# Cross-attention and feed-forward block on one core: small vectors in one transfer, first loads in another order, transposes of the identity in TensorE's first waits, new tables for the first batches

## The chip, the cores and the metric

The kernel runs on one core of a Trainium2 chip. The metric is the device time of one execution in microseconds (us). Three executions of the kernel before took 399.66, 400.51 and 401.6 us, median 400.51. The work of the core is done by TensorE (PE, with its weight loads as PEld), VectorE (DVE), ScalarE (ACT), GpSimd (POOL), and by 16 DMA engines that take their transfers from SyncE's queue (SP).

## The reference

Sixteen batches of 256 tokens with 256 channels go through one block: layer norm, cross-attention to 120 context rows with 16 heads of 16 channels and a temperature per head, residual sum, layer norm, and a gated feed-forward part with integer weights, residual sum.

```python
def block(x, ctx):                      # x (16, 256, 256), ctx (16, 120, 256), float32
    Q = layernorm(x) @ Wq.T + bq;  K = ctx @ Wk.T + bk;  V = ctx @ Wv.T + bv      # 16 heads of 16
    scores = Q @ K.T * 16 ** -0.5 / temperature                                   # per head
    x = x + (softmax(scores) @ V) @ Wo.T + bo
    n = layernorm(x)
    h = silu(n @ (w_gate / 127).T) * (n @ (w_up / 127).T)                         # 768 hidden
    return x + h @ (w_down / 127).T
```

## The kernel before, in words

Everything stays on the core: the weights are loaded once, and then 16 batches go through a software pipeline. Each engine has a list of numbered steps (`LENGTH` says how many), and a table written out by hand (`SLOTS`) says at which step of an engine each piece of each batch stands. `START` does the same for what happens once: weights, constants, first loads. An engine works through its list strictly in order and waits at a semaphore where an operand isn't there yet. So what stands behind a waiting instruction waits too, SP's transfers included.

Float32 operands are split in a high part and what is left of it, and products are sums of three such parts. Of one batch `n` the pieces are, in the order in which they depend on each other:

- `load x`, `stats1` and `var1` (DVE L666, L673), the reciprocal root in four small operations on POOL (`rsqrt`, L485 to L490), `norm1` (ACT L560), then four transposes on PE (`normT1`, L847), their high part on ACT (L537) and low part on DVE (L653).
- `q`: twelve products on PE (L828). The result is split in three bf16 parts: the first on ACT (`q hi`, L548), the rest on DVE (`q rest`, L660), the middle part on ACT (L554) and the last on POOL (`q third`, L500). There is one buffer for the three, so `q hi` of the next batch waits until SP has copied the parts of this one (six transfers into `qs`, L421).
- `k`: the same for two batches at once, from `ctx` (high part on ACT L611, low part on POOL L513, products L820), into `ks`.
- `A`: eight groups of score products (PE L938), each reduced to a maximum by DVE (L739). The negated maximum is transposed (L854), split (ACT L590, DVE L653) and copied by SP into two more rows of `qs` (L449).
- `B`: the scores once more (PE L948), now transposed and with the maximum subtracted, since `ks` has two rows of ones beside it; ACT takes exponentials (L575), `pv` is the product with V (PE L964).
- `attQ`, `attT`, `wo`, the second norm, `gateup` (PE L835, 768 hidden in six pieces with ACT and DVE between), `down`, and the store.

Before the first batch the weights are split: `wk`, `wq`, `wv`, `wo` on DVE (L628, L630). `wq` and `bq` are scaled by the temperature first (L635 to L646). The integer weights are converted on ACT (L532) and their low parts taken on DVE (L692). PE squares these low parts (L919), since they are zero for weights that fit, and a flag read from the result lets PE skip products later.

Three rows of buffers `ks` get their ones from DVE at its step 0 (L724), and `v_one` its ones at step 11 (L708). The small vectors (`bk`, the temperature as a row and as a column, `bv`, `bq`, `bo`) are six transfers of their own.

Of the kernel before, what the change touches and what calls it, by code (L numbers as in the profile page):

```python
# [8 lines left out]
I32 = mybir.dt.int32  # L9
# [4 lines left out]
P = 128  # L14
RING = 3
# [7 lines left out]
    ("k", 0): 3, ("normT1", 0): 1, ("q", 0): 1, ("v", 0): 0, ("shift", 0): 2, ("attQ", 0): 3, ("attQ", 1): 1, ("attT", 0): 3, ("wo", 0): 0,  # L23
# [12 lines left out]
LENGTH = {"PE": 576, "ACT": 507, "DVE": 611, "POOL": 161, "SP": 184}  # L36
# [4 lines left out]
    "squares": "5 6 8 9 10 16",  # L41
    "sum": "25",
    "read": "32",
    "int hi": "4 7 8",
    "ones rows": "0",
    "weight k": "1",
    "weight q": "7",
    "weight v": "10",
    "v ones": "11",
    "weight o": "13",  # L50
    "int lo": "15 16 20",
    "tell": "34",
    "told": "37",
    "load wk": "0",
    "load bk": "5",
    "load temp": "6",
    "load tempc": "8",
    "load bq": "9",
    "load bv": "7",
    "load wq": "10",  # L60
    "load wv": "11",
    "load wo": "12",
    "load wg": "13 14",
    "load wu": "15 16",
    "load wd": "17 18",
    "load bo": "43",
# [134 lines left out]
def steps(engine, step):  # L201

    for i in range(LENGTH[engine]):
        step(i)


def build(nc, x, ctx, wqT, bq, wkT, bk, wvT, bv, woT, bo, temp, tempc, wgT, wuT, wdT, out):
    NB, NQ, C = x.shape
    NKV = ctx.shape[2]
    H = temp.shape[0]  # L210
# [799 lines left out]
```

## Time and profile before

| | us |
|---|---|
| median of 3 runs | 400.51 |
| the profiled execution | 400.38 |
| its span | 398.2 |
| PE busy | 364.7 (92%) |
| DVE busy | 299.2 (75%) |
| ACT busy | 254.3 (64%) |
| POOL busy | 161.5 (41%) |

The profiled execution takes 400.38 us, 2.2 us more than its span, and lies 0.13 us under the median of the runs. A busy share is a mean over stages with different limits. The page also cuts the span in 40 slices of some 10 us each; a digit there is a share in tenths, for an engine's busy time or for the clock granted to TensorE. The chain of waits follows the end back to what released each step. A timeline lists instructions in order of time.

### The profile page before, as it was taken

The page shows a single profiled execution, that of the slowest core. Times are in us where ns is not written, and L with a number is a line of the kernel's source. Part 1 is how long each engine was busy: PE and PEld are TensorE (multiplying, and loading weights), DVE is VectorE, ACT ScalarE, POOL GpSimd, SP SyncE. Part 2 cuts the span into 40 slices and gives each one's busy share as a digit, 9 for nine tenths or more (in the row PEclk, how much of TensorE's full clock was granted, in tenths as well). Part 3 has the DMA queues.
Part 4 walks back from the last instruction along what each step waited for, and adds up shares of the span by engine and source line. Part 5 has one row for each costly group of instructions (what it writes and reads, how often), then busy time and mean ns, then how long its engine had stood idle before and what let it go on. Part 6 is the DMA issues. An engine that isn't in the chain of part 4 may idle for free.

```text
span 398.2 us, 9797 instructions
## 1 busy us (share of the span) xinstructions
PE 364.7 (92%) x3398; PEld 328.3 (82%) x3398; DVE 299.2 (75%) x734; ACT 254.3 (64%) x564; POOL 161.5 (41%) x282
## 2 busy tenths in 40 slices
PE   1566888999999999999999999999999999999985
PEld 1466866798999889999899898989889998887974
DVE  7783686787888769788788888787886788746753
ACT  1452376768577776766777687676766666676442
POOL 2264133355532653424526272635632241533322
PEclk9976599999999999999999999999999999999997
DMA  6944685993914281655726592748541440110000
GB/s 170 320 81 93 97 148 118 182 141 71 188 31 94 28 151 15 79 68 152 154 53 91 103 147 65 129 69 153 106 93 50 72 99 5 37 48 2 28 29 26
DMA packets 61748, 37.68 MB, mean 95 GB/s; under 512 B 34048, under 2 KB 61184, under 8 KB 61696
## 3 DMA queue, kind: packets, MB, share of 16 engines
q1 hardware_dynamic: 61696, 36.99, 48.2%
q8 instruction: 32, 0.52, 0.6%
q14 instruction: 20, 0.16, 0.2%
HBM read 14.04 MB, written 4.19 MB: 46 GB/s over the span
## 4 chain that ended last, share of the span: by engine, by line
PE 68%; DVE 8%; issue 6%; DMA 6%; POOL 5%; SPq 3%; ACT 3%; DVEq 0%; ACTq 0%; POOLq 0%
PE ps_w L835 30%; PE ps_w L828 9%; PE ps_b L948 6%; PE ps_o L964 6%; PE ps_a L938 5%; PE ps_w L847 4%; PE ps_w L820 4%; PE ps_w L868 3%; DMA ctx_raw<-ctx 2%; SPq L421 2%; DMA qs<-q 1%; DMA x_res<-x 1%; DVE ks L724 1%; DMA qs<-shiftT 1%; POOL q L500 1%
## 5 line engine op out<-in xcount | busy, mean ns | idle before, releaser
L495 POOL TENSOR_TENSOR hidT<-hid,hidT 128x256 fp32r<-128x256 f32 x80 | 58.4, 738 | 117.1 <-ACT hidT L568 116.9
L835 PE MATMUL ps_w<-xn2T,wg 128*128 128x256 f32 x384 | 101.3, 298 | 0.9 <-DVE k_rest L660 0.5
L835 PE MATMUL ps_w<-xn2T,wu 128*128 128x256 f32 x384 | 95.0, 281 | 0.0
L575 ACT ACTIVATE probs<-ps_b 120x512 f32<-120x512 f32 x128 | 76.0, 594 | 29.3 <-PE ps_b L948 28.9
L739 DVE TENSOR_REDUCE negmax<-ps_a 128x4 f32<-128x480 f32 x128 | 80.9, 650 | 12.7 <-PE ps_a L938 12.4
L835 PEld LDWEIGHTS ps_w<-xn2T,wg 128*128 128x128 f32 x384 | 72.4, 189 | 2.0 <-DVE k_rest L660 0.7
L835 PEld LDWEIGHTS ps_w<-xn2T,wu 128*128 128x128 f32 x384 | 72.5, 189 | 0.0
L835 PE MATMUL ps_w<-wd,hidT 128*128 128x256 f32 x384 | 55.5, 293 | 3.4 <-POOL hidT L495 2.3
L835 PEld LDWEIGHTS ps_w<-wd,hidT 128*128 128x128 f32 x384 | 48.6, 191 | 6.0 <-POOL hidT L495 2.9
L585 ACT ACTIVATE tanh_g<-ps_w 128x256 f32<-128x256 f32 x96 | 36.4, 381 | 26.0 <-PE ps_w L835 25.0
L948 PE MATMUL ps_b<-qs,ks 98*120 98x256 bf16 x256 | 50.3, 277 | 2.0 <-ACT probs L575 1.2
L796 DVE SCALAR_TENSOR_TENSOR hid<-tanh_g,ps_w 128x256 f32<-128x256 f32 x96 | 39.1, 413 | 17.4 <-ACT tanh_g L585 9.2
L938 PE MATMUL ps_a<-ks,qs 96*128 96x120 bf16 x512 | 45.9, 223 | 5.8 <-DMA ks<-k 3.6
L568 ACT ACTIVATE hidT<-hid 128x256 fp32r<-128x256 f32 x96 | 38.3, 415 | 18.2 <-DVE hid L800 17.5
L938 PEld LDWEIGHTS ps_a<-ks,qs 96*128 96x128 bf16 x512 | 32.1, 100 | 13.3 <-issue 5.7
L800 DVE TENSOR_TENSOR hid<-hid,ps_w 128x256 f32<-128x256 f32 x96 | 37.9, 413 | 1.1
L500 POOL TENSOR_TENSOR q<-q_rest,q 128x512 bf16<-128x512 f32 x16 | 20.2, 1262 | 39.7 <-ACT q L554 39.7
L948 PEld LDWEIGHTS ps_b<-qs,ks 98*120 98x120 bf16 x256 | 27.7, 133 | 9.6 <-ACT probs L575 5.5
L964 PE MATMUL ps_o<-probs,v_one 120*32 120x256 f32 x512 | 34.3, 385 | 0.0
L828 PE MATMUL ps_w<-xn1T,wq 128*128 128x256 f32 x192 | 29.3, 306 | 2.9 <-DVE xn1T L653 2.9
L828 PEld LDWEIGHTS ps_w<-xn1T,wq 128*128 128x128 f32 x192 | 26.3, 206 | 4.0 <-DVE xn1T L653 3.7
L828 PE MATMUL ps_w<-wo,attT 128*128 128x256 f32 x192 | 26.2, 286 | 0.0
(93 smaller groups left out, 593.4 us busy)
## 6 DMA issues: line engine op xcount, KB each, us to landing
qs<-q SPq DMA_DIRECT2D x96, 128.0 KB, 4.2
ks<-k SPq DMA_DIRECT2D x96, 60.0 KB, 2.9
x_tok<-x SPq DMA_DIRECT2D x16, 256.0 KB, 4.6
x_res<-x SPq DMA_DIRECT2D x16, 256.0 KB, 4.5
out<-y SPq DMA_DIRECT2D x16, 256.0 KB, 2.5
ctx_raw<-ctx SPq DMA_DIRECT2D x16, 120.0 KB, 3.6
y<-wgT SPq DMA_DIRECT2D x2, 384.0 KB, 7.0
x<-wuT SPq DMA_DIRECT2D x2, 384.0 KB, 7.7
```

Source lines behind the costliest of these rows:

```text
L495: nc.gpsimd.tensor_tensor(hidT[:, 1, f], hid[:, f % 2], hidT[:, 0, f].bitcast(F32), ALU.subtract).then_inc(hid_lo, 1)
L568: nc.scalar.activation(hidT[:, 0, f], hid[:, f % 2], ACT.Copy).then_inc(hi["hid"], 1)
L575: nc.scalar.activation(probs[0:NKV, e % PROBS], ps_b[0:NKV], ACT.Exp).then_inc(exp_done, 1)
L585: nc.scalar.activation(tanh_g[:, f % 2], bank_of("gateup", f)[:, 0:NQ], ACT.Tanh, scale=DEQ / 2).then_inc(tanh_done, 1)
L739: nc.vector.tensor_reduce(negmax[:, n % RING, qt, h0:h0 + AG], ps_a[ga % 2][:, 0:AG * NKV].rearrange("p (h k) -> p h k", h=AG), AX.X, ALU. ...
L796: nc.vector.scalar_tensor_tensor(hid[:, f % 2], tanh_g[:, f % 2], 1.0, ps[:, 0:NQ], ALU.add, ALU.mult).then_inc(gated_done, 1)
L800: nc.vector.tensor_tensor(hid[:, f % 2], hid[:, f % 2], ps[:, NQ:2 * NQ], ALU.mult).then_inc(emptied["gateup"], 1)
L828: last = nc.tensor.matmul(dst, lhsT, rhs, start=(k == 0 and one is sums[0]), stop=(k == len(one) - 1), skip_group_check=True)
L835: last = nc.tensor.matmul(dst, lhsT, rhs, start=(start and k == 0), stop=(stop and k == len(terms) - 1), skip_group_check=True)
L938: last = nc.tensor.matmul(ps_a[ga % 2][:, k * NKV:(k + 1) * NKV], qs[n % RING][0:KS_ROWS, h0 + k, qt * P:(qt + 1) * P], ks[n % RING][0:KS_ ...
L948: last = nc.tensor.matmul(ps_b[0:NKV, k * NQ:(k + 1) * NQ], ks[n % RING][:, gb * HG + k], qs[n % RING][:, gb * HG + k], start=True, stop=True)
L964: last = nc.tensor.matmul(ps_o[k % HQ * VW:(k % HQ + 1) * VW, k // HQ], v_one[n % RING][:, h], probs[0:NKV, count(n, GROUPS, h // HG) % PR ...
```

## The change

The six small vectors become one array of 128 x 534 words that is put together on the host, and one transfer (`load small`). SP's first loads stand in another order: `x` comes first, and `wv` and `wo` come later. The ones of `ks` are written as 32-bit words that hold two bf16 ones each, in three pieces at three steps, and PE waits for the piece of its batch. `v ones` moves to DVE's step 0. In `rsqrt` the first two operations swap. At 16 steps PE transposes the identity four times into `ps_b`, which nothing reads. The steps of the first eight or so batches are new on all engines; later ones keep their order.

```diff
-LENGTH = {"PE": 576, "ACT": 507, "DVE": 611, "POOL": 161, "SP": 184}
+LENGTH = {"PE": 592, "ACT": 507, "DVE": 613, "POOL": 161, "SP": 179}
 START = {
+    "warm": "0 1 2 3 4 5 6 8 11 12 35 36 37 40 41 43",
-    "ones rows": "0",
+    "ones row": "3 20 54",
-    "weight o": "13",
+    "weight o": "19",
-    "load wo": "12",
+    "load wo": "17",
...
 SLOTS = {
-    "q": "2 7 26 48 73 106 144 181 216 249 285 320 356 391 431 466",
+    "q": "10 16 34 63 91 122 161 195 232 265 301 336 372 407 447 482",
...
+    TWO_ONES = 0x3F803F80
...
+        smalls = sb("smalls", [P, 3 * CC + H + 2 * C])
+        edges = [0, CC, 2 * CC, 3 * CC, 3 * CC + H, 3 * CC + H + C, 3 * CC + H + 2 * C]
+        bk_col, bq_col, temp_col, temp_row, bv_row, bo_row = (smalls[:, a:b] for a, b in zip(edges, edges[1:]))
...
+                if i in start("load small"):
+                    sp.dma_start(smalls[:], small).then_inc(small_in, 16)
...
+                nc.gpsimd.tensor_tensor(vareps[:, which], meanvar[:, which, :, 1], eps_col[:], ALU.add).then_inc(eps_sem, 1)
                 nc.gpsimd.tensor_tensor(minus_mean[:, which], zero_col[:], meanvar[:, which, :, 0], ALU.subtract)
-                nc.gpsimd.tensor_tensor(vareps[:, which], meanvar[:, which, :, 1], eps_col[:], ALU.add).then_inc(eps_sem, 1)
...
-                if i in start("ones rows"):
-                    for r in range(RING):
-                        last = nc.vector.memset(ks[r][KS_ROWS:], 1.0)
-                    last.then_inc(k_ones_set, 1)
+                if i in start("ones row"):
+                    nc.vector.memset(ks[start("ones row").index(i)][KS_ROWS:].bitcast(I32), TWO_ONES).then_inc(k_ones_set, 1)
...
+                if i in start("warm"):
+                    for k in range(4):
+                        nc.tensor.transpose(ps_b[:, k * P:(k + 1) * P], ident[:], ident[:])
...
-                    if gb == 0 and n == 0:
-                        pe.wait_ge(k_ones_set, 1)
+                    if gb == 0 and n < RING:
+                        pe.wait_ge(k_ones_set, n + 1)
```

SP's queue at the start of the program, before: the weights of `k`, then `ctx`, then three batches of `x`, five small vectors, and the other weights (`y`, `x` and `x_res` are the buffers into which the integer weights go).

```order
L395 DMA probs<-wkT 128x2x256
L407 DMA ctx_raw<-ctx 128x2x120 x2
L412 DMA x_tok<-x 128x2x256 x3
L431 DMA bk_col<-bk 128x2
L433 DMA temp_row<-temp 128x16
L439 DMA bv_row<-bv 128x256
L435 DMA temp_col<-tempc 128x2
L437 DMA bq_col<-bq 128x2
L395 DMA probs<-wqT 128x2x256
L395 DMA probs<-wvT 128x2x256
L395 DMA probs<-woT 128x2x256
L400 DMA y<-wgT 128x768 x2
```

The same place now.

```order
L403 DMA x_tok<-x 128x2x256 x3
L398 DMA ctx_raw<-ctx 128x2x120 x2
L386 DMA probs<-wkT 128x2x256
L422 DMA smalls<-small 128x534
L386 DMA probs<-wqT 128x2x256
L391 DMA y<-wgT 128x768 x2
L391 DMA x<-wuT 128x768 x2
L403 DMA x_tok<-x 128x2x256
L386 DMA probs<-wvT 128x2x256
L391 DMA x_res<-wdT 128x3x256 x2
L412 DMA ks<-k 16x16x120 x3
L412 DMA qs<-q 16x8x512 x3
```

`x` has moved ahead of `wk`, the integer weights ahead of `wv`; the next row of the queue, behind three rows of `q` that wait for `q hi`, is now the load of `wo`.

DVE between the low part of the gate weights and the first maximum, before:

```order
L692 TENSOR_TENSOR wg<-y,wg 128x1536
L692 TENSOR_TENSOR wu<-x,wu 128x1536
L653 TENSOR_TENSOR xn1T<-ps_w,xn1T 128x512
L666 BN_STATS stats<-x_tok 128x6 x2
L779 TENSOR_TENSOR v_one<-ps_w,bv_row 120x16x16
L692 TENSOR_TENSOR wd<-x_res,wd 128x1536
L660 SCALAR_TENSOR_TENSOR q_rest<-ps_w,bq_col,q 128x256 x2
L673 BN_AGGR meanvar<-stats 128x2 x2
L739 TENSOR_REDUCE negmax<-ps_a 128x4 x4
```

The same place now.

```order
L673 TENSOR_TENSOR wg<-y,wg 128x1536
L758 TENSOR_TENSOR v_one<-ps_w,smalls 120x16x16
L634 TENSOR_TENSOR xn1T<-ps_w,xn1T 128x512
L654 BN_AGGR meanvar<-stats 128x2 x2
L609 CAST wo<-probs 128x512
L611 TENSOR_TENSOR wo<-probs,wo 128x512
L704 MEMSET ks 2x960
L673 TENSOR_TENSOR wu<-x,wu 128x1536
L673 TENSOR_TENSOR wd<-x_res,wd 128x1536
L641 SCALAR_TENSOR_TENSOR q_rest<-ps_w,smalls,q 128x256 x2
L718 TENSOR_REDUCE negmax<-ps_a 128x4 x4
```

The split of `wo`, which stood ahead of the gate weights, and one of the three pieces of ones now stand between them and the first maximum.

PE at the start of the program, now (before, the list began with the twelve products of `k`, then the four transposes of `xn`, then the twelve products of `q`):

```order
L904 MATMUL ps_b<-ident 128x128 x28
L826 MATMUL ps_w<-ident,xn 128x128 x4
L904 MATMUL ps_b<-ident 128x128 x4
L799 MATMUL ps_w<-ctxT,wk 128x240 x12
L807 MATMUL ps_w<-xn1T,wq 128x256 x12
L904 MATMUL ps_b<-ident 128x128 x8
```

`xn` has moved ahead of `k`, and 40 transposes of the identity stand around them; 24 more stand ahead of the first `B`. Up to the first gate-up product PE's list holds the same products as before, in another order, and these 64 transposes.

## Rows read from the trace of the kernel before

**Rows 1.** The page's slices: TensorE's granted clock in tenths.

```profile
PEclk9976599999999999999999999999999999999997
```

**Rows 2.** Busy time (instructions) by stretch: PE, PEld, DVE, ACT, POOL; clock, DMA.

```profile
0.00:80.00 80.00, 54.28 (x425) 46.33 (x425) 56.23 (x119) 39.30 (x73) 25.64 (x49) 0.87 0.71 151
80.00:350.00 270.00, 268.97 (x2640) 245.50 (x2639) 215.96 (x548) 191.09 (x435) 121.66 (x209) 1.00 0.50 91
```

**Rows 3.** The chain of waits: start, duration, what.

```profile
3.21 1.66 DVE ks L724
...
107.56 1.55 PE ps_w L820 x12
```

**Rows 4.** Timeline of TensorE: start, duration, instruction [idle before it, releaser].

```profile
8.83 2.89 PE L820 MATMUL ps_w<-ctxT,wk 128*128 128x240 f32 x12 [8.83 <-DVE wk L630]
...
17.71 2.90 PE L828 MATMUL ps_w<-xn1T,wq 128*128 128x256 f32 x12 [2.93 <-DVE xn1T L653]
...
25.32 2.82 PE L919 MATMUL ps_o<-wg 128*128 128x128 f32 x12 [2.20 <-DVE wg L692]
...
36.76 0.96 PE L938 MATMUL ps_a<-ks,qs 96*128 96x120 bf16 x8 [3.62 <-DMA ks<-k]
...
79.92 0.37 PE L835 MATMUL ps_w<-xn2T,wg 128*128 128x256 f32 x1
```

**Rows 5.** Issues on SP's queue, from the timeline.

```profile
0.93 0.43 SPq L395 DMA_DIRECT2D probs<-wkT  x1
...
32.34 3.92 SPq L421 DMA_DIRECT2D ks<-k  x6
```

**Rows 6.** DMA issues of the page: KB each, median us to landing.

```profile
ks<-k SPq DMA_DIRECT2D x96, 60.0 KB, 2.9
...
probs<-wkT SPq DMA_DIRECT2D x1, 256.0 KB, 2.8
...
probs<-woT SPq DMA_DIRECT2D x1, 256.0 KB, 6.9
```

**Rows 7.** Timeline of VectorE.

```profile
8.65 0.74 DVE L666 BATCH_NORM_STATS2 stats<-x_tok 128x6 f32<-128x256 f32 x2
...
13.59 0.22 DVE L635 RECIPROCAL temp_row<-temp_row 128x16 f32<-128x16 f32 x1
...
15.62 0.69 DVE L630 TENSOR_TENSOR wq<-probs,wq 128x512 fp32r<-128x512 f32 x1
...
21.52 0.88 DVE L660 SCALAR_TENSOR_TENSOR q_rest<-ps_w,bq_col,q 128x256 f32<-128x256 f32 x2 [1.27 <-ACT q L548]
...
23.54 1.73 DVE L692 TENSOR_TENSOR wg<-y,wg 128x1536 fp32r<-128x1536 int32 x1
...
37.35 1.22 DVE L739 TENSOR_REDUCE negmax<-ps_a 128x4 f32<-128x480 f32 x2 [0.41 <-PE ps_a L938]
```

**Rows 8.** Timeline of GpSimd.

```profile
1.18 0.29 POOL L473 TENSOR_SCALAR_AFFINE_SELECT ident<-ident 128x128 f32<-128x128 f32 x1 [0.24 <-POOL ident L471]
...
9.76 0.20 POOL L485 TENSOR_TENSOR minus_mean<-zero_col,meanvar 128x2 f32<-128x2 f32 x1 [2.03 <-DVE meanvar L673]
...
10.96 0.20 POOL L490 TENSOR_TENSOR norm_bias<-minus_mean,rstd 128x2 f32<-128x2 f32 x1
...
23.70 1.62 POOL L485 TENSOR_TENSOR minus_mean<-zero_col,meanvar 128x2 f32<-128x2 f32 x1 [8.52 <-DVE meanvar L673]
...
29.04 2.68 POOL L500 TENSOR_TENSOR q<-q_rest,q 128x512 bf16<-128x512 f32 x1
...
37.53 1.16 POOL L500 TENSOR_TENSOR q<-q_rest,q 128x512 bf16<-128x512 f32 x1 [5.81 <-ACT q L554]
```

**Rows 9.** Timeline of ScalarE.

```profile
12.53 1.08 ACT L560 ACTIVATE xn<-x_tok,norm_bias,rstd 128x256 f32<-128x256 f32 x2
...
16.31 1.48 ACT L532 ACTIVATE wg<-y 128x1536 fp32r<-128x1536 int32 x1 [0.89 <-DMA y<-wgT]
...
20.65 0.84 ACT L548 ACTIVATE q<-ps_w,bq_col 128x256 bf16<-128x256 f32 x2 [1.88 <-PE ps_w L828]
```

More of the change, by code:

```diff
@@ L22 @@
 BANKS = {
-    ("k", 0): 3, ("normT1", 0): 1, ("q", 0): 1, ("v", 0): 0, ("shift", 0): 2, ("attQ", 0): 3, ("attQ", 1): 1, ("attT", 0): 3, ("wo", 0): 0,
+    ("normT1", 0): 1, ("q", 0): 1, ("k", 0): 3, ("v", 0): 0, ("shift", 0): 2, ("attQ", 0): 3, ("attQ", 1): 1, ("attT", 0): 3, ("wo", 0): 0,
     ("normT2", 0): 3, ("gateup", 0): 2, ("gateup", 1): 0, ("gateup", 2): 1, ("gateup", 3): 2, ("gateup", 4): 3, ("gateup", 5): 0,
@@ L33 @@
 PAIRED = ("k", "k hi", "k rest", "k mid", "k third", "load ctx", "ctx hi", "ctx lo")
-LENGTH = {"PE": 576, "ACT": 507, "DVE": 611, "POOL": 161, "SP": 184}
+LENGTH = {"PE": 592, "ACT": 507, "DVE": 613, "POOL": 161, "SP": 179}
 JOB_KINDS = ("k", "normT1", "q", "v", "shift", "attQ", "attT", "wo", "normT2", "gateup", "down")
 START = {
[L41 to L44, printed above, removed]
-    "ones rows": "0",
[L46 to L49, printed above, removed]
-    "weight o": "13",
-    "int lo": "15 16 20",
-    "tell": "34",
[L53 to L61, printed above, removed]
-    "load wo": "12",
[L63 to L66, printed above, removed]
+    "warm": "0 1 2 3 4 5 6 8 11 12 35 36 37 40 41 43",
+    "squares": "17 18 21 22 23 27",
+    "sum": "45",
+    "read": "74",
+    "int hi": "3 8 9",
+    "v ones": "0",
+    "ones row": "3 20 54",
+    "weight k": "6",
+    "weight q": "9",
+    "weight v": "11",
+    "int lo": "15 21 22",
+    "weight o": "19",
+    "tell": "34",
+    "told": "42",
+    "load wk": "4",
+    "load small": "5",
+    "load wq": "6",
+    "load wg": "7 8",
+    "load wu": "9 10",
+    "load wd": "13 14",
+    "load wv": "12",
+    "load wo": "17",
 }
 SLOTS = {
[31 rows of a table removed]
[31 rows of a table added]
         "163 167 176 178 186 187 190 196 199 204 207 214 216 220 224 228 234 238 241 246 248 252 256 260 265 269 271 277 279 283 287 291 297 301 304 309 311 "
         "315 319 323 328 332 334 340 343 346 350 353 358 359 365 373 375 376 377 384 386 387 395 402 403 404 406 414 415 418 422 428 429 431 433 437 441 449 "
[6 rows of a table removed]
[6 rows of a table added]
         "263 267 278 281 285 289 295 299 310 313 317 321 326 330 342 344 348 352 363 364 378 379 382 383 393 394 407 408 412 413 420 423 432 434 439 440 444 "
         "446 458 459 465 466 472 475 480 481 485 486 489 490 495 496 498 500 502 504",
[1 row of a table removed]
[1 row of a table added]
         "264 268 270 282 286 290 296 300 303 314 318 322 327 331 333 345 349 354 355 368 369 380 385 389 390 399 400 410 411 416 417 425 426 436 438 442 443 "
[44 rows of a table removed]
[44 rows of a table added]
 }
@@ L204, in steps, with build @@
         step(i)
-def build(nc, x, ctx, wqT, bq, wkT, bk, wvT, bv, woT, bo, temp, tempc, wgT, wuT, wdT, out):
+def build(nc, x, ctx, wqT, wkT, wvT, woT, small, wgT, wuT, wdT, out):
     NB, NQ, C = x.shape
     NKV = ctx.shape[2]
-    H = temp.shape[0]
+    H = C // 16
     D = C // H
@@ L252, in build @@
         wd = sb("wd", [P, 2, FC, C], F32R)
-        temp_row = sb("temp_row", [P, H])
-        temp_col = sb("temp_col", [P, CC])
-        bq_col = sb("bq_col", [P, CC])
-        bk_col = sb("bk_col", [P, CC])
-        bv_row = sb("bv_row", [P, C])
-        bo_row = sb("bo_row", [P, C])
+        smalls = sb("smalls", [P, 3 * CC + H + 2 * C])
+        edges = [0, CC, 2 * CC, 3 * CC, 3 * CC + H, 3 * CC + H + C, 3 * CC + H + 2 * C]
+        bk_col, bq_col, temp_col, temp_row, bv_row, bo_row = (smalls[:, a:b] for a, b in zip(edges, edges[1:]))
         ident = sb("ident", [P, P])
@@ L317, in build @@
         weight_in = {k: sem(f"w{k}_in") for k in "kqvo"}
-        bk_in, temp_in, bv_in, bo_in = sem("bk_in"), sem("temp_in"), sem("bv_in"), sem("bo_in")
+        small_in = sem("small_in")
         gate_in, up_in, down_in = sem("gate_in"), sem("up_in"), sem("down_in")
@@ L390, in _ @@
         def _(sp):
-            def row(v):
-                return v.rearrange("(a n) -> a n", a=1)
             def load_weight(k, w):
@@ L429, in step @@
                         load_integers(k, start(name).index(i))
-                if i in start("load bk"):
-                    sp.dma_start(bk_col[:], bk).then_inc(bk_in, 16)
-                if i in start("load temp"):
-                    sp.dma_start(temp_row[:], temp.rearrange("h a b -> (a b) h").to_broadcast([P, H])).then_inc(temp_in, 16)
-                if i in start("load tempc"):
-                    sp.dma_start(temp_col[:], tempc).then_inc(temp_in, 16)
-                if i in start("load bq"):
-                    sp.dma_start(bq_col[:], bq).then_inc(temp_in, 16)
-                if i in start("load bv"):
-                    sp.dma_start(bv_row[:], row(bv).to_broadcast([P, C])).then_inc(bv_in, 16)
-                if i in start("load bo"):
-                    sp.dma_start(bo_row[:], row(bo).to_broadcast([P, C])).then_inc(bo_in, 16)
+                if i in start("load small"):
+                    sp.dma_start(smalls[:], small).then_inc(small_in, 16)
                 for n, _ in due("load ctx", i):
@@ L516, in step @@
                     if n == 0:
-                        pool.wait_ge(bo_in, 16)
+                        pool.wait_ge(small_in, 16)
                     for t in range(QT):
@@ L544, in highest @@
                 if kind == "k" and n == 0:
-                    act.wait_ge(bk_in, 16)
+                    act.wait_ge(small_in, 16)
                 act.wait_ge(full[kind], job_count(kind, 0, n))
@@ L632, in scale_query_weight @@
             def scale_query_weight():
-                dve.wait_ge(temp_in, 16 * 3)
+                dve.wait_ge(small_in, 16)
                 nc.vector.reciprocal(temp_row[:], temp_row[:])
@@ L775, in step @@
                         dve.wait_ge(v_ones_set, 1)
-                        dve.wait_ge(bv_in, 16)
+                        dve.wait_ge(small_in, 16)
                     at_least(dve, pv_done, count(n - RING, 2, 2))
@@ L968, in _ @@
             steps("PE", step)
-_ORDER = ["x", "ctx", "wqT", "bq", "wkT", "bk", "wvT", "bv", "woT", "bo", "temp", "tempc", "wgT", "wuT", "wdT"]
+_ORDER = ["x", "ctx", "wqT", "wkT", "wvT", "woT", "small", "wgT", "wuT", "wdT"]
 def kernel(**inputs):
@@ L993, in head_order, with all_partitions @@
         return v.reshape(-1, P // d, d, *v.shape[1:]).swapaxes(0, 1).reshape(v.shape)
+    def all_partitions(v):
+        return np.broadcast_to(v.reshape(1, -1), (P, v.size))
+    small = [chunks(a["bk"]), chunks(a["bq"]), chunks(np.repeat(a["temperature"], d)), all_partitions(a["temperature"]),
+             all_partitions(head_order(a["bv"])), all_partitions(a["bo"])]
     data = {
         "x": a["x"], "ctx": a["ctx_1024"].transpose(0, 2, 1),
-        "wqT": by_depth(a["Wq"].T), "bq": chunks(a["bq"]), "wkT": by_depth(a["Wk"].T), "bk": chunks(a["bk"]), "wvT": head_order(a["Wv"]).T, "bv": head_order(a["bv"]),
-        "woT": head_order(a["Wo"].T), "bo": a["bo"], "temp": a["temperature"],
-        "tempc": chunks(np.repeat(a["temperature"], d)),
+        "wqT": by_depth(a["Wq"].T), "wkT": by_depth(a["Wk"].T), "wvT": head_order(a["Wv"]).T, "woT": head_order(a["Wo"].T),
+        "small": np.concatenate(small, axis=1),
         "wgT": a["w_gate"].T, "wuT": a["w_up"].T, "wdT": a["w_down"].T,
```

162 rows, old and new, of the table SLOTS are left out of this document.

## The prediction, made before the changed kernel ran

> **What bounds the kernel now.** I read the busy time by stretch first. From 80 to 350 us PE is busy 268.97 of 270 us at a granted clock of 1.00; before that only 54.28 of 80 us [rows 2]. So the long middle is PE's own work, and a start that is shorter by some time brings the end forward by the same time, if PE still finds work from then on. PE's list has the same products up to the first gate-up product as before, plus 64 transposes, and that product starts at 79.92 us [rows 4]. The forecast is therefore one question: how much earlier does it start?
>
> In the slices of the clock the reader is to see that the third to fifth slice stand at 7, 6 and 5 tenths [rows 1]. The first two show 9, but the twelve `k` products at 8.83 took 2.89 us [rows 4], and the same twelve take 1.55 us at 107.56 [rows 3]: PE ran at its lower level (1.2 of 2.4 GHz) there too.
>
> The chain of waits begins with DVE's ones for `ks`, 1.66 us for each of three pieces [rows 3]. Then the timelines show where the start goes. PE does `q` of the first batch at 17.71, but the first score products stand at 36.76, behind 3.62 us of waiting for `ks` [rows 4]. In between lies POOL: the last part of `q` runs from 29.04 to 31.72, 2.68 us for what takes 1.16 us at 37.53, and ahead of it the small operation at 23.70 takes 1.62 us where it took 0.20 at 9.76 [rows 8]. DVE's low part of the gate weights (23.54 to 25.27) lies over the latter [rows 7]. SP then issues the rows of `k` in order, 0.65 us each (3.92 for six, [rows 5]). DVE begins the maxima at 37.35 [rows 7].
>
> **The change part by part.** I follow the first batch; all times of the changed kernel here are estimates.
>
> *Loads and norm.* The first transfer leaves at 0.93 [rows 5]; `wk` in that place landed 2.8 us later [rows 6]. `x` now has the place and the same size: 3.7. DVE's ones for `ks` are gone from its head; `v ones` stand there instead and end before 3.7 at the rate of a `ks` piece. Statistics 0.74; from their end to POOL's start 9.76 - 9.39 = 0.37 [rows 7, 8]: 4.8. POOL from 9.76 to 11.16, 1.40 [rows 8]: 6.2. The swap in `rsqrt` saves at most the 0.20 of one small operation; I count nothing. Normalisation 1.08 [rows 9]: 7.3, where it ended at 13.6.
>
> *Transposes of the identity.* Twelve 128x128 products at the lower clock took 2.82 us, 0.235 each [rows 4]. The 28 that stand first take at most 6.6 us, from 1.5 (the identity's end, [rows 8]) to 8.1, so they can hold the transposes of `xn` back by 0.8. Those take 0.9: 9.0. A copy of 512 columns on ACT is about half a normalisation, 0.54, and DVE's low part 0.69 like the one of `wq` [rows 7, 9]: 10.3. The next twelve transposes stand where PE waits for `wq` or for the second normalisation, and cost nothing unless the cover goes: 12 x 0.235 = 2.8. The last 24, ahead of the first `B`, lie under the maxima and the copying of the shift rows; uncovered they would cost up to 24 x 0.235 = 5.6.
>
> *Small vectors.* Five issues become one; `bo` no longer stands in the middle. The temperature now arrives with `bk`, ahead of `wq`, and scaling and splitting `wq` takes 13.59 to 16.31, 2.72 [rows 7]: 13.0. If this larger transfer were late by the whole 6.9 us that the slowest weight took [rows 6], issued at about 4, it would still be in by 11; that is a loss of less than 1 us.
>
> *`q` of the first batch.* Twelve products took 2.90 at the lower clock [rows 4], and 1.55 bounds them at the higher from below, roughly [rows 3]. I take the middle, 2.2: 15.2. Which level holds isn't shown by any row here, since PE works in bits from 8 to 13 us.
>
> By the Trainium skill (TensorE: Matmul & The Clock Gate, Part 1: The HAM clock gate) the slow clock is the default and activity lifts it; idling brings it down again. The durations above agree with the default, the 9s of the first slices don't. By this rule the opening block would lift the clock and the waits behind it could waste that: `q` would end at 14.6 or 15.9, and the sum below would come out 0.6 lower or 0.7 higher.
>
> `q hi` 0.84 [rows 9], `q rest` 0.88 [rows 7]: 16.1, 17.0. Middle part about 0.6, last part 1.16 [rows 8]: 18.8, where it was 31.72. DVE's gate weights stand beside it again; if they go first it ends 1.73 later, 20.5.
>
> *`k`.* Its middle part waits on ACT behind two conversions of integer weights of 1.48 [rows 9]: 17.6 + 3.0 + two copies of some 0.6 gives 21.8. Last part on POOL, no longer than the 1.16 of `q`: 23.0. SP needs two issues and one, 0.65 each: 23.8, landing 2.9 later [rows 5, 6]: first scores about 26.7, 10 us earlier than 36.76.
>
> *The wait for `wo`.* This is where I expect the new bound. `wo` is now loaded behind the three rows of `q hi`: 16.1 + 3 x 0.65 = 18.1. It lands between 2.8 and 6.9 us later [rows 6]: 20.9 to 25.0; I take the middle, 22.95, since neither row is nearer: there are other transfers, but not a full queue. DVE waits for it, and behind the wait stand the split of `wo` (two passes of at most 0.69), a piece of ones (half of 1.66), the low parts of the other integer weights (2 x 1.73) and `q rest` of the second batch (0.88): 1.4 + 0.8 + 3.5 + 0.9 = 6.6 [rows 3, 7]. First maximum at 29.6 (27.5 to 31.6). It was 37.35: 7.8 us earlier (5.8 to 9.9). POOL's lost race and the clock of `q` shift SP's place and so the wait by less than these ends.
>
> *From there to gate-up.* Before, 79.92 - 37.35 = 42.6 us. The same pieces follow each other, one batch's exponentials, `pv`, `wo`, second norm. I take the same length. Sum: 400.38 - 7.8 = 392.6. The profiled execution lies 0.13 us below the median of the runs; I leave that out.
>
> **The rivals.**
> 1. *Half of it is lost on the way.* `wo` lands last (25.0) and half of the 24 transposes ahead of the first `B` aren't covered (2.8). The gain is 5.8 - 2.8 = 3.0: 397.4. For it: SP and DVE are strictly in order, and SP's queue holds rows of `q` and `k` that wait. Against: the maxima alone take 8 x 0.61 = 4.9 us of cover [rows 7].
> 2. *More than forecast.* `wo` lands like a transfer in an empty queue (9.9 earlier), and the scores and `k` products that PE did below full clock in the fourth and fifth slice [rows 1] run faster. One cold set of twelve gives 1.3 (2.89 - 1.55): 400.38 - 11.2 = 389.2. For it: the transposes keep PE active. Against: gaps remain.
> 3. *No change.* The gate-up start hangs on something that doesn't move, such as transfers that fill the queue late in the start (DMA share 0.71 over 80 us, [rows 2]). 400.4. Against: the chain of waits up to there is a string of waits in order, each released by one that comes earlier.
> 4. *Slower.* The new tables of the first eight batches open waits inside PE's full stretch: two score groups in a row, the second waiting for a maximum of 0.61 us [rows 7]. Batches 1 to 7 have 56 groups. From 13 such waits on the gain of 7.8 is gone; with 18 the time is 400.38 - 7.8 + 11.0 = 403.6. For it: DVE has 80% of its time taken in that stretch (215.96 of 270). Against: PE lost only 1 us in all of it [rows 2], with groups placed alike.
>
> **How the numbers follow.** Forecast 392.6: 0.50, its own range 390.5 to 394.8 from the two ends of `wo`. Rival 1: 0.18; rival 2: 0.18; rival 3: 0.08; rival 4: 0.06. A measurement of this kernel can tell about 0.5%, 2 us, from no change: faster is below 398.4. The forecast, rival 2 and most of rival 1 are: 0.84. Within: rival 3 and a rest of rival 1, 0.10. Slower: 0.06. The range runs from 388 (under rival 2) to 398 (over rival 1); about 0.16 is left out, most of it above.
>
> **What would show it.** Right: the normalisation of the first batch near 7 us, the last part of `q` near 19, the load of `wo` issued near 18 and DVE idle behind it, the first maximum near 30, the first gate-up product near 72, and 80 to 350 us as full as before. Wrong: a first maximum after 33, an interval from it to gate-up that is much longer than 42.6, or idle PE after 80. If the clock stands at its higher level from 10 to 45, rival 2 is nearer.

## The result and the profile after

| | before | changed |
|---|---|---|
| median of 4 runs each, same chip, us | 400.95 | 395.25 |
| lowest and highest, us | 399.66 to 401.6 | 392.89 to 396.52 |
| the profiled execution, us | 400.38 | 392.89 |
| its span, us | 398.2 | 390.6 |

The ratio of the times is 0.9873, with a 95% interval of 0.984 to 0.9905. The change makes the kernel faster, by 1.3%. Executions in a second, slower state (three of before beside e1 to e4, one of e2) are left out of every median and ratio below. The forecast was 392.6, and the median lies 2.65 above it, inside the range. The profiled execution lies 0.3 above it, but it is the fastest of the four, 2.4 under their median.

The clock's line of the page of the changed kernel, to be laid beside [rows 1]:

```profile
PEclk9685999999999999999999999999999999999997
```

It has two hollows now, in the second to fourth slice, where before it had one. The busy time by stretch, columns as in [rows 2]:

```profile
0.00:80.00 80.00, 67.93 (x556) 60.42 (x557) 60.03 (x137) 43.62 (x83) 24.75 (x53) 0.87 0.89 154
80.00:340.00 260.00, 258.40 (x2551) 234.76 (x2551) 209.22 (x528) 184.28 (x423) 114.68 (x205) 1.00 0.51 92
29.00:43.00 14.00, 13.65 (x96) 13.10 (x96) 9.20 (x19) 4.32 (x10) 3.46 (x6) 0.63 1.00 119
```

The clock's mean over the first 80 us reads 0.87 as before, but the two readings don't compare: in the first 20 us of before it reads 1.00 where twelve products took 2.89 and 2.90 us, the lower level [rows 4]. The middle loses 1.6 of 260 us; in the same stretch of before it was 1.0. From 29 to 43 us PE has work nearly all the time, at a mean clock of 0.63.

PE's timeline in the changed kernel (start, duration, what, in brackets the idle time ahead of it and what ended that), beside [rows 4]:

```profile
1.52 5.55 PE L904 MATMUL ps_b<-ident 128*128 128x128 f32 x28 [1.52 <-POOL ident L454]
7.57 0.66 PE L826 MATMUL ps_w<-ident,xn 128*128 128x128 f32 x4 [0.50 <-ACT xn L541]
9.89 1.61 PE L799 MATMUL ps_w<-ctxT,wk 128*128 128x240 f32 x12 [1.23 <-DVE wk L611]
13.85 2.90 PE L807 MATMUL ps_w<-xn1T,wq 128*128 128x256 f32 x12 [2.35 <-issue]
28.92 0.58 PE L920 MATMUL ps_a<-ks,qs 96*128 96x120 bf16 x8 [1.13 <-DMA ks<-k]
37.62 2.88 PE L799 MATMUL ps_w<-ctxT,wk 128*128 128x240 f32 x12
72.89 0.36 PE L814 MATMUL ps_w<-xn2T,wg 128*128 128x256 f32 x1
384.60 2.97 PE L814 MATMUL ps_w<-wd,hidT 128*128 128x256 f32 x14 [0.27 <-DVE hidT L742]
```

The first scores come 7.84 us earlier than at 36.76, the first gate-up product 7.03 earlier than at 79.92. The time of the execution behind that product is 392.89 - 72.89 = 320.0, before 400.38 - 79.92 = 320.5. So in the profile all of the gain but 0.5 is made in the start, as forecast.

The twelve products of `k` show the two levels of the clock: 1.61 at the higher, behind the opening block of transposes, and 2.88 at the lower, at 37.62. The twelve of `q` took 2.90: the wait of 2.35 ahead of them lay in between, and the clock read 0.76 from 12 to 14 us and 0.50 from 14 to 18.

POOL, beside [rows 8], ACT, beside [rows 9], and DVE, beside [rows 7], in the changed kernel:

```profile
19.27 2.61 POOL L481 TENSOR_TENSOR q<-q_rest,q 128x512 bf16<-128x512 f32 x1 [1.51 <-ACT q L535]
23.00 1.10 POOL L481 TENSOR_TENSOR k<-k_rest,k 128x480 bf16<-128x480 f32 x1 [1.12 <-ACT k L535]
```

```profile
6.42 1.09 ACT L541 ACTIVATE xn<-x_tok,norm_bias,rstd 128x256 f32<-128x256 f32 x2 [4.41 <-POOL norm_bias L471]
16.78 0.84 ACT L529 ACTIVATE q<-ps_w,smalls 128x256 bf16<-128x256 f32 x2 [2.03 <-PE ps_w L807]
```

```profile
8.18 1.65 DVE L611 TENSOR_TENSOR wk<-probs,wk 128x512 fp32r<-128x512 f32 x1
13.05 0.69 DVE L611 TENSOR_TENSOR wq<-probs,wq 128x512 fp32r<-128x512 f32 x1
17.65 0.88 DVE L641 SCALAR_TENSOR_TENSOR q_rest<-ps_w,smalls,q 128x256 f32<-128x256 f32 x2 [1.23 <-ACT q L529]
19.11 1.74 DVE L673 TENSOR_TENSOR wg<-y,wg 128x1536 fp32r<-128x1536 int32 x1
24.16 0.43 DVE L609 CAST wo<-probs 128x512 fp32r<-128x512 f32 x1 [0.85 <-DMA probs<-woT]
30.59 1.21 DVE L718 TENSOR_REDUCE negmax<-ps_a 128x4 f32<-128x480 f32 x2
```

The last part of `q` (POOL, 19.27) lost the race against DVE's gate weights (19.11) again: 2.61 us, where that of `k`, nearly as large, takes 1.10. The Trainium skill (SBUF — State Buffer, Who interferes with whom) says that a DVE instruction with two inputs in SBUF gets in the way of a GpSimd one that reads there. These rows agree; the loss goes both ways, since DVE's low part of `wk` at 8.18 took 1.65, and not the 0.69 of `wq`, beside a low part of `ctx` on POOL that ran from 8.09 to 9.29.

The issue of `wo` on SP's queue, beside [rows 5], and the landings of the first 60 us (KB of each, then median us from issue), beside [rows 6]:

```profile
19.55 0.60 SPq L386 DMA_DIRECT2D probs<-woT  x1
```

```profile
smalls<-small SPq DMA_DIRECT2D x1, 267.0 KB, 4.9
probs<-wkT SPq DMA_DIRECT2D x1, 256.0 KB, 4.2
probs<-woT SPq DMA_DIRECT2D x1, 256.0 KB, 4.6
```

The chain of waits of the changed kernel, beside [rows 3], its longest pieces of the start:

```profile
3.46 4.24 DMA probs<-wkT
8.18 1.66 DVE wk L611
9.89 1.61 PE ps_w L799 x12
11.49 2.35 issue
13.85 2.91 PE ps_w L807 x12
20.48 1.47 ACT wd L513
24.22 4.57 DMA ks<-k
37.86 2.64 PE ps_w L799 x12
```

DVE's ones no longer stand in it. It goes over the split of the weights, the slow `q`, ACT's integer weights (ahead of the middle part of `k`), the last row of `k` (4.57 us to land) and the slow stretch. The landing of `wo`, which the prediction expected as the new bound, isn't on it.

### The profile page after: what moved, and what is told of

Read it like the earlier page. It is cut to its first block, busy times and chain, and to the rows that moved or that the text cites. A ratio compares the mean times of both kernels' runs of the same rounds, so it can differ in the third digit from the quotient of the medians.

```text
span 390.6 us, 9920 instructions
## 1 busy us (share of the span) xinstructions
PE 370.2 (95%) x3462; PEld 334.0 (86%) x3462; DVE 297.1 (76%) x734; ACT 253.7 (65%) x564; POOL 153.8 (39%) x282
## 4 chain that ended last, share of the span: by engine, by line
PE 79%; DVE 5%; ACT 4%; issue 4%; DMA 3%; POOL 2%; SPq 1%; POOLq 0%; DVEq 0%; ACTq 0%
PE ps_w L814 31%; PE ps_w L807 11%; PE ps_o L946 7%; PE ps_b L930 7%; PE ps_a L920 7%; PE ps_w L799 5%; PE ps_w L826 5%; PE ps_w L847 3%; DMA ks<-k 1%; PE ps_o L898 1%; DMA x_res<-x 1%; DMA probs<-wkT 1%; ACT probs L556 1%; PE ps_w L833 1%; DVE negmax L718 1%
## 5 line engine op out<-in xcount | busy, mean ns | idle before, releaser
L814 PE MATMUL ps_w<-xn2T,wu 128*128 128x256 f32 x384 | 93.9, 279 | 0.0
```

The source lines that it names most:

```text
L814: last = nc.tensor.matmul(dst, lhsT, rhs, start=(start and k == 0), stop=(stop and k == len(terms) - 1), skip_group_check=True)
```

## The experiments

All twelve with their times; before ran on the same chip beside each series of four, with a median of 401.94 (first four kernels), 402.03 (next four) and 402.58 (last four). A ratio is not exactly the quotient of the two medians. Starts and clock are those of the one profiled execution of each, and the clock's column compares only kernels whose PE begins alike, for the first 20 us or so can read 1.00 at the lower level.

| kernel | median us | ratio to before (95%) | first maximum | first gate-up | clock 0 to 80 |
|---|---|---|---|---|---|
| e1 no transposes | 395.75 | 0.9861 (0.9817 to 0.9905) | 30.91 | 75.67 | 0.89 |
| e2 `wo` early | 392.47 | 0.9784 (0.9728 to 0.984) | 31.14 | 73.13 | 0.87 |
| e3 more transposes | 393.45 | 0.9806 (0.9763 to 0.9848) | 30.19 | 74.39 | 0.91 |
| e4 old tables | 398.91 | 0.9916 (0.9882 to 0.995) | 38.15 | 81.25 | 0.89 |
| e5 one small transfer only | 398.04 | 0.9914 (0.9881 to 0.9946) | 37.33 | 76.59 | 0.91 |
| e6 squares later | 396.01 | 0.9855 (0.9816 to 0.9894) | 29.69 | 74.43 | 0.89 |
| e7 filled to the scores | 389.72 | 0.9713 (0.9675 to 0.9751) | 31.30 | 70.08 | 1.00 |
| e8 three together | 392.95 | 0.9757 (0.9704 to 0.981) | 29.65 | 73.79 | 0.94 |
| e9 the changed kernel again | 394.5 | 0.9801 (0.9756 to 0.9846) | 30.45 | 74.67 | 0.87 |
| e10 six small transfers | 398.64 | 0.9889 (0.9838 to 0.9939) | 32.93 | 78.16 | 0.85 |
| e11 `bo` early only | 399.34 | 0.9923 (0.9893 to 0.9953) | 37.03 | 79.78 | 0.85 |
| e12 e7 and `wo` early | 387.69 | 0.9632 (0.9594 to 0.967) | 28.98 | 67.16 | 1.00 |

The changed kernel itself stands at 0.9873 in one comparison and at 0.9801 in another (e9). So ratios from different series that are less than 0.7% apart tell nothing; I compare within a series where I can.

**What the transposes are worth (e1).** The changed kernel without its 64 transposes.

```diff
-    "warm": "0 1 2 3 4 5 6 8 11 12 35 36 37 40 41 43",
+    "warm": "",
```

> The changed kernel without its 64 transposes of the identity, all else the same. Theory A (the order of the first batches brings the gain): the transposes lift the clock for the first k products only, which takes them from 1.6 back to 2.9 us, and k stands ahead of q by more than that; so first maximum within 1.5 us of the changed kernel's 30.6 and 395 to 397 us in all. Theory B (the transposes bring it by the clock): first maximum after 33 and 398 us or more.

0.9861 lies between the two ratios of the changed kernel, so the transposes as they were placed show no gain and no cost. PE in e1:

```profile
10.23 2.91 PE L799 MATMUL ps_w<-ctxT,wk 128*128 128x240 f32 x12 [1.62 <-DVE wk L611]
14.18 2.90 PE L807 MATMUL ps_w<-xn1T,wq 128*128 128x256 f32 x12 [1.04 <-issue]
38.86 2.89 PE L799 MATMUL ps_w<-ctxT,wk 128*128 128x240 f32 x12
```

Without them the first products of `k` run at the lower level too (2.91, not 1.61). From 29.6 to 43.2 the clock is down, over the same stretch in which the changed kernel is slow. The transposes lift the clock early, and it falls again in the waits behind them.

**Whether the wait for `wo` is the bound (e2).** `wo` is loaded right behind `wv`.

```diff
-    "load wo": "17",
+    "load wo": "12",
```

> The changed kernel with wo loaded right behind wv. Theory A (DVE's wait for wo, 0.85 us at 24.2, sets the first maximum): DVE doesn't wait there, the first maximum comes 0.5 to 0.9 earlier, near 30, and the time falls by as much, 394.5. Rival (the k rows set it, which ACT makes after two integer conversions and SP lands at 28.8): the DVE wait goes but the first maximum is at 30.2 or later and the time is the same within 0.4, 395.

DVE in e2:

```profile
23.98 1.16 DVE L609 CAST wo<-probs 128x512 fp32r<-128x512 f32 x1
31.14 1.21 DVE L718 TENSOR_REDUCE negmax<-ps_a 128x4 f32<-128x480 f32 x2
```

The wait is gone (no bracket), but the first maximum isn't earlier: the cast now takes 1.16 where it took 0.43, and the splits of `wk` and `wq` came some 0.8 later in this execution. So neither the theory nor the rival came out as written. The time, 392.47, is lower than that of the changed kernel in either comparison, but the ratio's interval overlaps that of e9 and touches the other; what the wait is worth alone isn't settled by this run.

**Whether a faster clock helps (e3, e7).** e3 adds 44 transposes in PE's waits up to step 19; e7 has 16 more at step 19, so that PE is busy up to the first scores.

```diff
-    "warm": "0 1 2 3 4 5 6 8 11 12 35 36 37 40 41 43",
+    "warm": "0 1 2 3 4 5 6 8 9 9 10 10 10 10 11 12 15 16 16 19 19 19 19 19 19 35 36 37 40 41 43",
-                if i in start("warm"):
+                for _ in range(start("warm").count(i)):
```

(e7; e3 has `19 19` in place of the six.)

> The changed kernel with 44 more transposes of the identity in TensorE's waits before the first k, q and score products. If the clock then stays at its upper level from 10 to 40 us, q takes 1.5 instead of 2.9 us and the scores, squares and k products from 30 to 40 take half: gate-up 3 to 5 us earlier, 390.5 to 392.5 us. Rival (they only run into the work behind them, or the clock falls all the same): 395 to 397.

> The changed kernel with 60 more transposes of the identity instead of the 44 of the run before: the 16 new ones fill TensorE's wait of 2.75 us ahead of the first score products, where the clock fell. Theory (the clock falls for idle PE and pays in the stretch of scores and squares): the clock stays up until past 33, the maxima end 2 to 4 us earlier than the 39.5 of that run, 389.5 to 392 us. Rival: it falls in the next wait, or the transposes hold the scores up; 393 to 395.

PE in e3:

```profile
28.60 0.84 PE L920 MATMUL ps_a<-ks,qs 96*128 96x120 bf16 x8 [2.75 <-DMA ks<-k]
38.23 2.90 PE L799 MATMUL ps_w<-ctxT,wk 128*128 128x240 f32 x12
```

and in e7:

```profile
28.20 0.58 PE L920 MATMUL ps_a<-ks,qs 96*128 96x120 bf16 x8 [0.54 <-DMA ks<-k]
35.76 1.60 PE L799 MATMUL ps_w<-ctxT,wk 128*128 128x240 f32 x12
42.19 0.38 PE L930 MATMUL ps_b<-qs,ks 98*120 98x256 bf16 x2
```

The stretch of the scores in e7, and for e9 (the changed kernel in its other profile) the same:

```profile
29.00:43.00 14.00, 12.52 (x122) 11.21 (x122) 12.10 (x24) 5.48 (x12) 3.73 (x6) 1.00 0.85 118
```

```profile
29.00:43.00 14.00, 12.95 (x77) 12.37 (x78) 7.79 (x16) 2.00 (x5) 3.45 (x6) 0.51 0.82 117
```

In e3 one wait of 2.75 us was left ahead of the first scores, the clock fell at 28.8, and it was down to 42.4; its time, 393.45, lies between the two that were expected. In e7 that wait is 0.54, no wait between the first `k` products and the first scores is longer than 0.97, and the clock stays at its higher level from the opening block to 371.4. PE is as busy in both stretches, but e7 does 122 products where e9 does 77. Its first maximum is later than e9's (31.30 to 30.45; `wo` landed late, DVE waited 2.80 for it), and yet its first `B` comes at 42.19 and not 47.53. From maximum to `B` that is 17.1 us in e9, mostly at the lower level, and 10.9 at the higher. In time, e7 (0.9713) and e9 (0.9801) are from different series, 0.9% apart; e12 below, of e9's own series, has the same filling and one edit more.

**What the tables are worth (e4, e5).** e4 is before with one small transfer, the ones by words, the swap in `rsqrt` and the new order of loads; its other tables and its lack of transposes are before's. e5 is before with one small transfer alone.

```diff
-    "load bk": "5",
-    "load temp": "5",
...
-    "load bo": "43",
+    "load small": "5",
```

(This is e5; e4 also has the changed kernel's steps for the loads of `x`, `ctx` and the weights.)

> The kernel before with the small vectors in one transfer, the ones by words, the swap in rsqrt and the new order of first loads, but its own tables and no transposes. Theory A (the tables bring the gain): 398.5 to 401 us, the last part of the first q still blocked beside DVE's integer weights and the first score products after 34. Rival (loads and the freed DVE head bring it): 395 to 397.5.

> The kernel before with nothing changed but the small vectors, which come in one transfer at the place of the first of them. Theory A (they are hidden behind DVE's ones and the products of k): the same within 0.5%, first maximum near 37. Rival (what the old tables with all else new gained, 0.8%, is theirs): 0.6 to 1% faster.

In e4 the first maximum comes at 38.15, in e5 at 37.33, before at 37.35. In e1, which has the tables and no transposes, it comes at 30.91. So the new tables, and not the loads, the ones or the transposes, bring the first maximum forward. But both kernels are 0.9% faster than before, which the forecast had not counted. In e5's profile the first scores start as before (36.73), but the clock rises at 40.4 instead of 48.5. PE in e5:

```profile
36.73 0.96 PE L917 MATMUL ps_a<-ks,qs 96*128 96x120 bf16 x8 [2.47 <-DMA ks<-k]
44.00 1.58 PE L799 MATMUL ps_w<-ctxT,wk 128*128 128x240 f32 x12
```

The twelve products of `k` at 44.00 take 1.58, at the higher level; and the first gate-up product is 3.33 earlier than before. That is one execution, and the fastest of the nine (395.38). e4's profile has its gate-up 1.33 later than before and spent 1.9 us less behind it, 318.6 to 320.5. The profiles thus don't name one place for the 0.9%.

**Which of the six transfers it is (e10, e11).** e10 is the changed kernel with six small transfers, five of them at the place of the one, and `bo` in the middle of the start again. e11 is before with `bo` loaded among the first.

```diff
-    "load small": "5",
+    "load bk": "5",
+    "load temp": "5",
+    "load tempc": "5",
+    "load bq": "5",
+    "load bv": "5",
+    "load bo": "40",
```

```diff
-    "load bo": "43",
+    "load bo": "9",
```

> The changed kernel with its small vectors in six transfers again: bk, the temperature twice, bq and bv at the place of the one transfer, bo ahead of the first load of x_res. Theory A (the tables bring the gain, and the one transfer adds little to them): the gate weights arrive up to 2 us later, which holds up k and q of the first batch by 1 to 2 us; 396 to 398. Theory B (the gain is that of the one transfer, 0.9% with the old tables too): 398.5 to 400.5.

> The kernel before with the load of bo moved from between the rows of k and ctx of its third batches (SP step 43) to behind bq (step 9), all else old. If the one transfer gained its 0.9% by taking bo out of SP's queue ahead of the load of ctx and x_res: 0.5 to 0.9% faster. If it gained by the five transfers at the head: the same within 0.4%.

e11 alone gives 0.9923, as much as e4 and e5 within their intervals. With the old tables the five at the head therefore cost nothing that shows, and what the six cost goes with `bo`. e10 has lost 0.9% against e9 of the same series (the intervals overlap a little), as its second theory had it; which of the six does it there, this run doesn't tell. How `bo` costs 3 us stays open. The chain of waits of before does hold its issue, behind the last row of `k` and right ahead of a load of `ctx`:

```profile
61.40 0.61 SPq L441
...
62.52 3.57 DMA ctx_raw<-ctx
```

But that is 0.61 us, and in the profile of e11, where the chain goes another way, gate-up starts only 0.14 earlier than before. Of the 1.77 us that the two profiled executions differ, 0.78 lie in the last 14 products (2.70 us before, 1.92 in e11), ahead of which the clock had fallen in before and not in e11. Of e10's loss in the profile, 2.5 us at the first maximum is the wait for `wo`:

```profile
26.50 0.43 DVE L630 CAST wo<-probs 128x512 fp32r<-128x512 f32 x1 [3.15 <-DMA probs<-woT]
```

It was issued at 19.48 in e9 and e10 alike, and landed in 4.5 and 7.0. But it took 6.4 in e7 too, which has no such transfers, and `bo` is issued only at 57.5 in e10, so this isn't `bo`'s doing.

**Whether the squares hold the scores up (e6, e8).** PE's squares of the integer weights stand between the first groups of scores. e6 moves four of six behind them; e8 has this, e2 and e7 together.

```diff
-    "squares": "17 18 21 22 23 27",
+    "squares": "17 18 29 31 32 33",
```

> The changed kernel with four of the six squares of integer low parts moved on PE from between the first four score groups to behind the fifth. Theory (these 24 products at the lower clock make DVE wait 1.3 us twice between its first maxima): the waits go, the eight maxima end 1.5 to 3 us earlier than at 38.9, gate-up comes 1 to 3 us earlier, 392 to 394 us. Rival (PE's own backlog at the lower clock sets the shift, wherever the squares stand): the maxima move but the transposed maxima at 40.3 and gate-up at 72.9 don't by more than 0.5; 395.

> The changed kernel with wo loaded early, the squares later and the 60 more transposes. If the three bounds come one after another: first maximum near 30, the eight maxima done by 36, gate-up near 68.5, 388 to 390 us. If they stand for the same wait: no better than the best of the three alone, 391 to 393.

DVE in e6:

```profile
29.69 2.54 DVE L718 TENSOR_REDUCE negmax<-ps_a 128x4 f32<-128x480 f32 x4
```

Four maxima now run in one go, and gate-up still starts at 74.43, hardly earlier than in e9; after 80 us PE waits 2.4 for the rest of a later `k`. So the rival is nearer: the maxima move and gate-up doesn't. In e8 the second groups of scores waited for maxima (1.78 us of idle PE where the squares had stood), and the clock was down from 31.1 to 41.3. Of its single executions the fastest, 388.9, has a mean clock of 0.996, and those from 392.3 to 394.2 have 0.977 to 0.987. e12 below is e8 with the squares in their old place: all six of its executions have a clock of 0.993 or more, and its interval (0.9594 to 0.967) lies under that of e8 (0.9704 to 0.981). So the squares serve as filling where they stood, and the three together were no better than the best of them alone, as the second expectation had it.

**The same kernel again (e9), and the best pair (e12).**

> The changed kernel once more, beside the three below on one chip. If single executions differ by where the clock rises and falls, its times spread over 392.5 to 397 as before, with the ratio to the kernel before at 0.984 to 0.990.

> The changed kernel with the 60 more transposes (389.7 us) and wo loaded early as well. If DVE's wait for wo sets the first maximum once the clock stays up: 0.4 to 0.9 us earlier, 389. Rival: the k rows set it and wo only takes their place on the DMA engines; 389.5 to 390.5.

The times of e9 spread as expected (393.46 to 397.17), but its ratio of 0.9801 lies outside the 0.984 to 0.990 that was expected. e12 is e7 with e2's line. The clock's line of e12's page:

```profile
PEclk9999999999999999999999999999999999999997
```

then DVE's cast of `wo` and first maxima in e12, and PE's first gate-up product:

```profile
21.82 1.16 DVE L609 CAST wo<-probs 128x512 fp32r<-128x512 f32 x1
28.98 2.43 DVE L718 TENSOR_REDUCE negmax<-ps_a 128x4 f32<-128x480 f32 x4
```

```profile
67.16 0.36 PE L814 MATMUL ps_w<-xn2T,wg 128*128 128x256 f32 x1
```

At 387.69 it beats both kernels: against e9, of the same series, the intervals are 0.9594 to 0.967 and 0.9756 to 0.9846. The first maximum comes 2.3 us earlier than in e7 (31.30) and gate-up 2.9 (70.08), more than was expected, for in e7 `wo` landed late. There the chain of waits goes over its landing, and so it does in e10, where the clock is down in the score stretch:

```profile
18.50 6.35 DMA probs<-woT
```

```profile
19.48 7.00 DMA probs<-woT
```

(First e7, then e10.) In the changed kernel and in e9 the chain goes over `ks` instead. So by these profiles it is a late landing, at either level of the clock, that makes `wo` the bound.

## Why the prediction was right, and where its sizes were not

**The mechanism held.** The first gate-up product was forecast at 72.1 and came at 72.89; from the first maximum to it 42.6 was forecast, 42.3 measured; behind it the length is the same within 0.5 us. That execution is the fastest of its four; in e9's profile, which lies at the median of its series, gate-up came at 74.67, and from the first maximum to it 44.2. So the closeness of 72.1 to 72.89 is in part luck of the execution. e4, with the old tables, has its first maximum 0.8 us later than before, e1, with the new ones, 6.4 earlier. Rival 3 (no change) and rival 4 (waits in the full stretch: 1.6 us idle in 260) fell. The median lies between the forecast and rival 1 (397.4), but not by that rival's mechanism: `wo` landed in 4.6, not 6.9. (The forecast's own range should have ended at 400.38 - 5.8 = 394.6, not 394.8; the median lies above both.)

**The first steps came close, by errors that cancel.** Normalisation ended at 7.5 (7.3), the opening block took 5.55 (at most 6.6), and the transposes of `xn` were done at 8.2 (9.0). The split of `wq` ended at 13.7 (13.0). The last part of `q` began at 19.27 and lost the race, as allowed for: 21.9 in place of 18.8 or 20.5. That of `k` ended at 24.1 (23.0).

**The clock of `q` was mis-sized.** I took 2.2 between two levels; it was 2.90, the lower. By the durations the clock rose near 6.0, inside the opening block (28 transposes took 5.55, where 28 x 0.235 is 6.6); it fell at 13.0, in the wait of 2.35 us, and `q` ended at 16.75, since `wq` was late too. The rule of the Trainium skill (TensorE: Matmul & The Clock Gate, Part 1: The HAM clock gate), that activity lifts the clock and idling lowers it, agrees with these rows.

**The landing of `ks` was mis-sized.** I took 2.9, the median over the whole run [rows 6]; in the changed kernel the row on the chain took 4.57, with the DMA share over the first 80 us at 0.89, where it was 0.71. First scores were at 28.92 (26.7).

**The wait for `wo` wasn't the bound that I named.** It was issued later (19.55, not 18.1) and landed in 4.6, near the middle that I took. DVE stood idle 0.85 for it, and the first maximum came at 30.59, 1.0 late: the 6.6 us from landing to maximum were right (24.16 to 30.59, 6.4). But the chain to gate-up goes over the landing of `ks` and PE's work at the lower clock, not over `wo`. e2, where its removal didn't bring the maximum forward, began 0.8 late and settles little. Where `wo` landed late (6.4 in e7, 7.0 in e10), the chain does go over it.

**The small vectors were counted at less than 1 us.** This term has the largest miss: alone they gave 0.9914 (4.0 us of medians), and `bo`'s move alone 0.9923 (3.2). I priced five issues at the head, which show nothing with the old tables, and took `bo`'s place for free. That the total came out right was in part luck: it has a part that I had left out, and the tables' share of the median is smaller than the forecast's 7.8: e10, which has all but the one transfer, gained 3.9 us.

**Median and profile.** The sum was made against one execution of before that lay at its median. Single executions spread by some 4 us in the changed kernel and 5 to 6 in before, and those of before tend to be faster at a higher mean clock (beside e1 to e4: 397.83 at 0.978, 403.19 at 0.96); the four of the changed kernel don't show it (392.89 at 0.967, 395.69 at 0.97). The changed kernel's profiled execution lies 2.36 under its median, and that is most of the 2.65 between median and forecast.

**What was left on the table.** Rival 2 counted on a faster clock in the score stretch. It didn't come by this change (0.63 from 29 to 43), but it is there to be had: e7.

## What to carry to other kernels

A start that is a chain of waits is priced well by walking that chain through the new order, row by row; take the landing times from the stretch of the start, where the queue is full (4.57 us on the chain here), and not from a median over the whole run (2.9). Filling PE's early waits paid here only where the filling left no long wait up to the point from which PE has its own work: 64 transposes with a wait of 2.35 us behind them gave nothing that shows, 124 with none over 0.97 gave about 1%. And when the clock is what an edit changes, or a transfer lands at another time, one profile is not enough, for the executions of one kernel differ by as much as the edit.

## What the runs showed of the hardware that was not expected

- The clock of the profile reads 1.00 in the first 24 us of the kernel before, and of e1, also where the products run at the lower level: twelve `k` products took 2.89 there [rows 4], and 2.91 in e1. The durations tell the level there, the first slices of the clock don't.
- The clock can fall at the end as well: the last 14 products took 2.97 in the changed kernel and 1.90 in e7, 1.1 us with the same work.

```profile
383.07 1.90 PE L814 MATMUL ps_w<-wd,hidT 128*128 128x256 f32 x14 [0.27 <-DVE hidT L742]
```

- One transfer of 128 KB late in the start (`bo`, issued at 61.4) costs some 0.8% of the time in the kernel before (e11: 0.9923), though its issue takes 0.61 us and no more than that stands in the chain of waits. e5 and e10 moved it together with five others and found about as much.
- The same transfer of `wo`, issued at the same 19.48, took 4.5 us to land in e9 and 7.0 in e10.
